# Scoring layer 1's first head group beside the last eight experts, and moving the second batch's norm one step later

## The diff under test

Step -1 of layer 1 is taken away. Group 8's sixteen scores go, two a unit, into units 26 to 33 (one between the gate and up products, one after them), into banks 6 and 7 and without packing; VectorE reduces them at the head of its unit, ahead of the hidden product. The first fills move from unit 22 to 21, the projection of group 8 to unit 22, that of group 9 to unit 23, the turns of group 8 to units 24 and 25, those of group 9 to units 30 and 31. The maxima of group 8 are turned after unit 33. The down product of unit 33 and its add, the statistics of the second batch and its root go to step 0, the root to GpSimd; ScalarE normalises the second batch in step 1, where the two fills now lie.

```diff
-ROOTS = ((0, 0), (0, 1), (1, 1), (2, 0), (2, 1), (3, 1))
-NEWTONS = ((1, 0), (3, 0))
-DVE_NORMS, POOL_NORMS = ((0, 0), (1, 1), (3, 1)), ((2, 1),)
+ROOTS = ((0, 0), (0, 1), (1, 1), (2, 0), (3, 1))
+NEWTONS = ((1, 0), (2, 1), (3, 0))
+DVE_NORMS = ((0, 0), (1, 1), (3, 1))
+LAST_DOWN_AT = 1
+ADDED_AT = (2, 3)
+SECOND_NORM_AT = (2, 4, 5, 6)
+SECOND_FILL_AT = ((8, 13), (8, 14))
+SCORED_FROM = FFN_FROM - 8
+NEXT_TURNED_IN = (30, 31)
...
 def score_tile(g, u):
     if g < GROUPS:
-        return u // TPB, u % TPB, SEQ, u % 2, 0
+        return u // TPB, u % TPB, SEQ, BANK_S1[u % 2], 0
+    if g == GROUPS:
+        return u // TPB, u % TPB, P * (u % TPB + 1), CHAIN[u % 2], 0
...
 # TensorE
+            def score_beside(n, k):
+                if SCORED_FROM <= n < FFN_FROM:
+                    scores(GROUPS, 2 * (n - SCORED_FROM) + k)
             def gate_up(n):
                 for k in range(2 * CH):
+                    if k == CH:
+                        score_beside(n, 0)
...
                     gate_up_part(n, k)
+                score_beside(n, 1)
...
             def scores(g, u):
+                if g == GROUPS and u == 2 * (NEXT_TURNED_IN[0] - SCORED_FROM + 1):
+                    pe.wait_ge(qT_taken, 2 * g + 3)
+                if g == GROUPS and u == 2 * (NEXT_TURNED_IN[0] - SCORED_FROM + 1) + 1:
+                    pe.wait_ge(kT_taken, 4 * g + 6)
...
-                    if layer and c == -1 and u in (0, 1):
-                        down(FFN_FROM - 2 + u)
+                    if m == GROUPS and u == LAST_DOWN_AT:
+                        down(FFN_FROM - 1)
...
-                if n == 22:
+                if n == 21:
                     for c in range(CH):
                         norm_to_features(2, 0, c)
-                if n in (24, 25):
-                    for j in range(2):
-                        project(GROUPS, n - 24, j)
-                if n == 28:
-                    turn_first(GROUPS)
-            for c in range(-1, GROUPS):
+                if n in (22, 23):
+                    for unit in range(2):
+                        for j in range(2):
+                            project(GROUPS + n - 22, unit, j)
+                if n in (24, NEXT_TURNED_IN[0]):
+                    turn_first(GROUPS + n // NEXT_TURNED_IN[0])
+                if n in (25, NEXT_TURNED_IN[1]):
+                    turn_second_q(GROUPS + n // NEXT_TURNED_IN[1])
+                    turn_second_k(GROUPS + n // NEXT_TURNED_IN[1])
+            for p in range(2):
+                turn_maxes(GROUPS, p)
+            down(FFN_FROM - 2)
+            for c in range(GROUPS):
                 attention_step(1, c)
...
 # VectorE, the expert units
                 context_of_last(n)
+                if n >= SCORED_FROM:
+                    for u in range(2):
+                        reduce(GROUPS, 2 * (n - SCORED_FROM) + u)
+                if n == FFN_FROM - 4:
+                    split_max(GROUPS, 0)
+                if n == FFN_FROM - 1:
+                    split_max(GROUPS, 1)
                 hidden(n)
...
+            add_down(FFN_FROM - 2)
+            for c in range(GROUPS):
                 attention_step(1, c)
 # VectorE, the attention step
-                    if layer and c == -1 and u == 10:
-                        variances(1)
-                        root(2, 1)
+                    if m == GROUPS and u in ADDED_AT:
+                        add_down(FFN_FROM - 1, (ADDED_AT.index(u),))
+                    if m == GROUPS and 4 <= u < 4 + TPB:
+                        if u == 4:
+                            dve.wait_ge(y_added, TPB * FFN_FROM)
+                        statistics(TPB + u - 4)
+                    if m == GROUPS and u == 8:
+                        variances(1)
+                        dve.wait_ge(var_ready, 6)
+                        estimate(1)
...
-                    if layer and c == 7 and u == 6:
-                        scale_down(FFN_FROM + 2)
+                    if layer and c in (1, 3, 7) and u == 6:
+                        scale_down(FFN_FROM + (1, 3, 7).index(c))
 # ScalarE
-                    if layer and c == -1 and u == 10:
-                        root(2, 1)
+                    if m == GROUPS + 1 and u in SECOND_NORM_AT:
+                        normalise(2, TPB + SECOND_NORM_AT.index(u))
...
+                if n == FFN_FROM - 1:
+                    act.activation(SD[:, TPB:], ident[:, 0:TPB], ACT.Exp)
+                    for p in range(2):
+                        take_mT(GROUPS, p)
                 hidden_hi(n)
 # GpSimd, the attention step
                     mask_probs(m, 2)
                     mask_probs(m, 3)
+                    if c == 0:
+                        root(2, 1)
...
-                if layer and c == -1:
-                    normalise(2, 1)
```

More of the change, by code:

```diff
@@ L74 @@
 FIRST_UNIT_AT = ((4, 7, 10, 15), (4, 8, 12, 15))
+FIRST_SPLIT_IN = ((5, 6), (2, 4))
 WEIGHTS_IN = (16, 17, 18, 19, 23, 24)
-ROOTS = ((0, 0), (0, 1), (1, 1), (2, 0), (2, 1), (3, 1))
-NEWTONS = ((1, 0), (3, 0))
-DVE_NORMS, POOL_NORMS = ((0, 0), (1, 1), (3, 1)), ((2, 1),)
+ROOTS = ((0, 0), (0, 1), (1, 1), (2, 0), (3, 1))
+NEWTONS = ((1, 0), (2, 1), (3, 0))
+DVE_NORMS = ((0, 0), (1, 1), (3, 1))
 DVE_TILES = (4, 8, 10)
-ACT_NORMS = ((0, 1), (1, 0), (2, 0), (3, 0), (3, 1))
+ACT_NORMS = ((0, 1), (1, 0), (2, 0), (2, 1), (3, 0), (3, 1))
 SHIFTS = ((0, 1), (2, 0), (3, 1))
+LAST_DOWN_AT = 1
+ADDED_AT = (2, 3)
+SECOND_NORM_AT = (2, 4, 5, 6)
+SECOND_FILL_AT = ((8, 13), (8, 14))
 NORM_AT = (7, 9)
@@ L108, in score_tile @@
     if g < GROUPS:
-        return u // TPB, u % TPB, SEQ, u % 2, 0
+        return u // TPB, u % TPB, SEQ, BANK_S1[u % 2], 0
+    if g == GROUPS:
+        return u // TPB, u % TPB, P * (u % TPB + 1), CHAIN[u % 2], 0
     pair, (head, qt, column, turn) = u // 8, PACKED[u % 8]
-    return 2 * pair + head, qt, P * (qt + 1), (5 * pair + turn) % 2, column
+    return 2 * pair + head, qt, P * (qt + 1), BANK_S1[(5 * pair + turn) % 2], column
 def turn_of(g, u):
-    if g < GROUPS:
+    if g <= GROUPS:
         return 16 * g + u, 16 * g + u - 1
@@ L125, in turn_from @@
     return [k for k in range(8 * (u // 8), 8 * (u // 8) + 8) if PACKED[k % 8][3] == PACKED[u % 8][3]
-            and u % 8 in FIRSTS] if g >= GROUPS else [u]
+            and u % 8 in FIRSTS] if g > GROUPS else [u]
 def run_from(g, u):
@@ L172, in project_bank, with maxes_bank @@
 def project_bank(g, unit):
-    return T0 if unit == 0 else T1 if g % GROUPS == 0 else T2
+    return T0 if unit == 0 else T1 if g in (0, GROUPS, GROUPS + 1, GROUPS + 2) else T2
+def maxes_bank(g, p):
+    return CHAIN[p] if g == GROUPS else T2
+SCORED_FROM = FFN_FROM - 8
+NEXT_TURNED_IN = (30, 31)
 def two_layers(nc, x, wqkv, bqkv, wo, bo, rope, mask, ident_in, router_w, router_b, ties, stream_w,
@@ L292, in two_layers @@
         var_ready, std_ready = sem("var_ready"), sem("std_ready")
-        rstd_ready, normed, normed_pool = sem("rstd_ready"), sem("normed"), sem("normed_pool")
+        rstd_ready, normed = sem("rstd_ready"), sem("normed")
         shift_ready, normed_act = sem("shift_ready"), sem("normed_act")
@@ L451, in norm_to_features @@
                     pe.wait_ge(routed, BATCH)
-                for names, s in ((DVE_NORMS, normed), (POOL_NORMS, normed_pool), (ACT_NORMS, normed_act)):
+                for names, s in ((DVE_NORMS, normed), (ACT_NORMS, normed_act)):
                     if (l, half) in names:
@@ L481, in project @@
                 if unit == 0 and j == 0:
-                    need(pe, qT_taken, 2 * g - 1 if i else 0)
+                    if g == GROUPS + 1:
+                        pe.wait_ge(qkv_taken, 4 * g - 2)
+                    elif g == GROUPS + 2:
+                        pe.wait_ge(mT_taken, 2 * GROUPS + 1)
+                    else:
+                        need(pe, qT_taken, 2 * g - 1 if i else 0)
                     if i in (0, TPB):
@@ L489, in project @@
                 if unit == 1 and j == 0 and i:
-                    need(pe, mT_taken, 2 * g - 2)
+                    if g != GROUPS + 1:
+                        need(pe, mT_taken, 2 * g - 2)
                     pe.wait_ge(qkv_taken, 4 * g)
-                    if layer and i == 1:
-                        pe.wait_ge(y_added, TPB * FFN_FROM)
                 col = GW * column_of(g)
@@ L516, in turn_first @@
                     pe.wait_ge(ident_r_ready, 1)
-                    pe.wait_ge(qkv_taken, 4 * g + 4)
+                    pe.wait_ge(qkv_taken, 4 * g + 4 + 4 * layer)
                 else:
                     pe.wait_ge(kT_taken, 4 * g)
-                if i == 2:
+                if g == GROUPS + 1:
+                    pe.wait_ge(s1_reduced, 16 * GROUPS + 2 * (NEXT_TURNED_IN[0] - SCORED_FROM + 1))
+                if g == GROUPS + 2:
+                    pe.wait_ge(qkv_taken, 4 * g + 4)
+                if i == 2 + layer:
                     features_there(norm_fill(2 * layer, 1, 0) + 1)
@@ L531, in turn_second_q @@
                 pe.wait_ge(kT_taken, 4 * g + 2)
```

(150 more changed lines are left out.)

2 lines of the change are left out of this document (removed).

## What the kernel has to compute

```python
x = x + _L0_attn_ref(_layernorm(x), Wq, bq, ...)          # 16 heads of 16, rope, softmax
x = x + _L0_ffn_ref(_layernorm(x), gate_weight, ...)      # shared expert + 16 experts, weighted
x = x + _L1_attn_ref(_layernorm(x), w_qkv, b_qkv, ...)    # the part that the change starts earlier:
    qkv = x @ w_qkv + b_qkv
    scores = jnp.einsum('bhqd,bhkd->bhqk', q, k) * d ** (-0.5)
    scores = jnp.where(causal, scores, -inf)
    attn = softmax(scores); out = attn @ v; out @ w_proj + b_proj
x = x + _L1_ffn_ref(_layernorm(x), gate_w, up_w, ...)     # 704 inner features
```

## The kernel as it stood

| what | before |
|---|---|
| time, median of 3 runs | 526.35 us (525.15 to 526.39) |
| profiled execution | 525.38 us, its span 523.7 us |
| granted TensorE clock | 0.996 |
| busy: PE, DVE, ACT, POOL | 96%, 69%, 63%, 50% of the span |
| chain that ended last | PE 81%, DVE 8%, ACT 4%, issue 3%, POOL 2% |

### One profiled run, no edit

One profiled execution on the slowest core, in us unless ns is written; L12 is line 12 of the kernel. 1 busy time (PEld: TensorE's weight loads), 2 busy tenths in 40 slices (PEclk: granted clock), 3 DMA queues, 4 the chain that ended last, 5 costly groups with the idle time before them and its releaser, 6 DMA issues.

```text
span 523.7 us, 9541 instructions
## 1 busy us (share of the span) xinstructions
PE 500.9 (96%) x3294; PEld 385.8 (74%) x3294; DVE 359.3 (69%) x973; ACT 331.5 (63%) x579; POOL 263.2 (50%) x305
## 2 busy tenths in 40 slices
PE   6999999999998999999999999989999999899997
PEld 5875665665654478888888988867777776568886
DVE  4887777777786567757666555888777778527632
ACT  4457778768668666564467354367777776776641
POOL 6346353422432155667887777543542223346781
PEclk9899999999999999999999999999999999999999
DMA  7300000000001012223333222300000000011231
GB/s 246 133 2 1 1 31 1 2 0 1 31 31 32 30 44 77 92 65 118 91 91 91 76 77 91 92 0 2 1 2 2 1 2 0 3 32 61 91 100 40
DMA packets 10558, 24.69 MB, mean 47 GB/s; under 512 B 1680, under 2 KB 3216, under 8 KB 10512
## 3 DMA queue, kind: packets, MB, share of 16 engines
q1 hardware_dynamic: 10512, 24.10, 14.8%
HBM read 23.04 MB, written 1.05 MB: 46 GB/s over the span
## 4 chain that ended last, share of the span: by engine, by line
PE 81%; DVE 8%; ACT 4%; issue 3%; POOL 2%; DMA 1%; SPq 0%; POOLq 0%; DVEq 0%; ACTq 0%
PE psum L439 15%; PE psum L441 15%; PE psum L440 15%; PE psum L570 10%; PE psum L604 9%; PE psum L583 9%; PE psum L506 5%; DVE maxes L957 2%; PE psum L445 2%; ACT probsT L1343 2%; DMA stage_qkv<-in_wqkv 1%; PE psum L558 1%; DVE xT_lo L892 1%; DVE resid L1180 1%; DVE masked_scores L962 1%
## 5 line engine op out<-in xcount | busy, mean ns | idle before, releaser
L1343 ACT ACTIVATE probsT<-psum 128x512 f32<-128x512 f32 (+1 forms) x216 | 123.0, 583 | 64.3 <-PE psum L583 62.5
L1538 POOL TENSOR_TENSOR we_lo<-stage_w,we_hi 128x768 fp32r<-128x768 f32 x46 | 85.2, 1853 | 66.0 <-ACT we_hi L1419 65.6
L957 DVE TENSOR_REDUCE maxes<-psum 128x1 f32<-128x512 f32 x128 | 85.8, 686 | 33.0 <-PE psum L570 31.7
L570 PE MATMUL psum<-kT,qT 128*128 128x512 f32 (+3 forms) x256 | 94.2, 400 | 6.0 <-DVE maxes L957 2.5
L583 PE MATMUL psum<-qT,kT 128*128 128x512 f32 (+3 forms) x256 | 89.4, 383 | 2.4 <-ACT probsT L1343 1.9
L962 DVE CUSTOM_DVE_ANT_0 masked_scores<-psum,causal_mask 128x512 f32<-128x512 f32 (+3 forms) x128 | 58.6, 488 | 23.3 <-PE psum L570 22.7
L439 PE MATMUL psum<-xT_hi,we_hi 128*128 128x512 f32 x184 | 73.7, 400 | 0.0
L441 PE MATMUL psum<-xT_hi,we_lo 128*128 128x512 f32 x184 | 72.6, 395 | 0.0
L570 PEld LDWEIGHTS psum<-kT,qT 128*128 128x128 f32 x256 | 44.6, 189 | 37.8 <-DVE maxes L957 21.7
L440 PE MATMUL psum<-xT_lo,we_hi 128*128 128x512 f32 x184 | 72.3, 393 | 0.0
L1631 POOL TENSOR_TENSOR h_lo<-probsT,h_hi 128x512 fp32r<-128x512 f32 x46 | 60.6, 1318 | 18.3 <-ACT h_hi L1442 18.3
(11 more groups left out here) (192 smaller groups left out, 1052.6 us busy)
## 6 DMA issues: line engine op xcount, KB each, us to landing
stage_w<-in_stream_w SPq DMA_DIRECT2D x46, 384.0 KB, 3.0
stage_qkv<-in_wqkv SPq DMA_DIRECT2D x2, 768.0 KB, 6.1
out<-resid SPq DMA_DIRECT2D x8, 128.0 KB, 2.5
b_qkv<-in_bqkv SPq DMA_DIRECT2D x2, 384.0 KB, 5.6
resid<-in_x SPq DMA_DIRECT2D x2, 256.0 KB, 4.5
resid<-in_x SPq DMA_DIRECT2D x1, 512.0 KB, 6.4
stage_wo<-in_wo SPq DMA_DIRECT2D x2, 256.0 KB, 5.6
b_o<-in_bo SPq DMA_DIRECT2D x2, 128.0 KB, 6.0
```

Of the source, the lines that this page charges most:

```text
L570: mm = pe.matmul(PS[:, BANK_S1[bank], column:column + keys], QT[g % 2][:, h // 2, qt * P:(qt + 1) * P], KT[g % 2][:, h, 0:keys], start=Tru ...
L957: dve.tensor_reduce(MX[g % 2][:, h, qt:qt + 1], got, AX.X, ALU.max).then_inc(s1_reduced, 1)
L1343: act.activation(PT[:, first:first + n, q0:SEQ], got, ACT.Exp, scale=SCALE).then_inc(exp_done, 1)
L1538: pool.tensor_tensor(WE[n % WRING][1][:, :], stage_w[n % 2][:, :], WE[n % WRING][0][:, :].bitcast(F32), ALU.subtract).then_inc(we_lo, 1)
```

## Timing with the edit

Run time stayed within half a per cent, down by 0.26%.

| what | before | after |
|---|---|---|
| time, median | 526.26 us (524.76 to 527.80, 20 runs) | 525.00 us (523.26 to 526.31, 20 runs) |
| profiled span | 523.7 us | 521.6 us |

The changed kernel is faster: its time is 0.9974 of the one before, with a 95% interval of 0.9963 to 0.9985, so 1.4 us of 526. The forecast was 2.6 us. Of the 2.1 us between the two spans 0.51 us lie ahead of the part that was changed (unit 21 starts at 275.10 us in one trace and at 274.59 us in the other); 1.5 us belong to the change. Executions of one kernel differ by up to 3 us, so differences under 1 us are read here from windows of the traces that are cut at the same pieces of work.

What follows compares the result with a forecast made beforehand. TensorE was taken as the limit where the change acts. The terms -12.5 + 7.4 + 1.2 + 1.3 gave -2.6 us, so 523.7 us, with a range of 520.6 to 527.0.

Steps and rivals of the forecast that it cites:

- the opening step: Last expert's gate and up products to layer 1's first transposed score: 5 us in place of 17.5, 12.5 us less.
- waiting at the handover to the attention: Before down product of expert 32: TensorE waits 1.2 us for its bank behind VectorE's work, counted within the 5 us.
- moved work in the units: TensorE's full units: scores 2.7 us, group 9's projection 2.6 us, seven groups of four transposes 2.1 us; 7.4 us added.
- price of 0.17 us a score: In TensorE's full units: sixteen scores, on average 0.17 us by their columns, 2.7 us in all.
- the units in which group 9's turned queries are awaited: Allowance of 1.2 us in these units; reductions stand ahead of the hidden product, but VectorE has room.
- steps 0 and 1 together: Attention: step 0 takes last expert's add and statistics, step 1 two fills and a normalise awaiting GpSimd's root; 1.3 us more.
- steps 2 and 3: Attention steps after step 1: the prediction's sum has no term for them.
- strongest way to the other side: Eight units each lose about 0.7 us, reductions delaying the down product; ends at 528.1 us. Slower by over 0.3%: chance 0.16.

Runs made afterwards that it cites:

- the late norm alone: Kernel before with only the second batch's root on GpSimd in step 0, its normalises on ScalarE and fills in step 1; 526.94 us, 1.0013 of it.

## Looking back

### Why the forecast had the right side and twice the size

The main cause of the measured gain: the opening step of layer 1, 17.49 us between the last expert's gate and up products and the first transposed score, was held up by VectorE, which was busy for 15.68 us of it. TensorE idled there for 2.33 us, in four waits that each ended with an operation of VectorE, and filled further waits with about 2.1 us of dummy transposes: with half of the dummies taken from the kernel before, the step had 1.03 us less of busy time and became only 0.20 us shorter, and the kernel took 526.15 us beside 526.36 us. The change carries the step's work into units where TensorE is full and leaves 4.61 us, 12.88 us less. 7.80 us of it come back as TensorE work inside the units, 1.56 us as idle there and 2.03 us in steps 0 to 3: 1.49 us are kept, and 1.4 us were measured. The late norm is no part of the gain: with it alone on the kernel before, the time was 526.94 us beside 526.41 us.

Point by point:

- The prediction said that TensorE bounds this part, that the opening step would shrink by 12.5 us to 5 us, with 1.2 us of waiting at the handover to the attention. It shrank by 12.88 us to 4.61 us, with 0.63 us of waiting, for VectorE's add as foreseen. The size is right. That TensorE is the limit holds for the units; the opening step itself was held up by VectorE.
- It counted 7.4 us of moved work in the units: sixteen scores, one projection, seven sets of four transposes. The busy time grew by 7.80 us. The total is near, in part by luck. The changed kernel has fifteen scores there (the last one stands at the handover, where the prediction had counted it already) and six more sets of transposes than before, which at the prediction's own prices is 6.95 us. Its price of 0.17 us a score does not come out of its row either: 0.23 us for 512 columns gives 0.14 us for the mean of 320. The units with two scores and no turns (26, 27, 29 and 32) grew by 0.54, 0.41, 0.34 and 0.40 us.
- It left TensorE's work in step 0 out of the sum: the down product of unit 33 comes in (1.44 us by the one of expert 31), and two fills (the turning of the normed second batch into features) and three sets of transposes leave. By luck they nearly cancel; the busy time of step 0 went from 14.26 to 13.66 us.
- It allowed 1.2 us for "the units in which group 9's turned queries are awaited". The place was right; the wait was 1.55 us, because VectorE takes the copy of these queries behind a split of maxima (1.29 us there, where its median is 0.17 us), a hidden product (0.69 us) and an add of a down product (1.65 us). With the copy put ahead of the add, the units lost this wait whole (65.46 in place of 67.01 us) and the kernel took 523.71 us.
- It allowed 1.3 us for steps 0 and 1 together. They cost 1.17 us: step 0 became 0.21 us shorter, though TensorE waits 0.88 us there for VectorE, which does the second batch's statistics first, and step 1 became 1.38 us longer. About 0.8 us of step 1 is the two fills themselves (0.4 us each), which only moved there from step 0; in another 0.24 us the first fill waits for ScalarE's fourth normalise.
- It put steps 2 and 3 at nothing, without a reason. This is the step that failed: they cost 0.86 us. In step 2 (0.58 us) the projection of the second batch waits 0.36 us for VectorE's low half of the second fill. With the late norm alone on the kernel before, steps 1 and 2 had the very lengths of the changed kernel, so these costs are the late norm's; beyond the fills and the two waits named, 0.57 us of them are not resolved. In step 3 (0.28 us) VectorE's split of the maxima takes 0.82 us in place of 0.17 us, beside a split of expert weights on GpSimd that the change moved to the end of step 2, and TensorE turns these maxima later; with the late norm alone, where GpSimd does nothing at that place, the step took 14.21 us as before.
- Its strongest way to the other side, 0.7 us lost in each of the eight units because a reduction stands ahead of the hidden product, did not happen. Apart from the one wait of 1.55 us the trace shows next to no idle TensorE in the units.

So the sum of -2.6 us stands against -1.49 us by the traces: -0.4 at the opening, +0.76 in the units (of it 0.4 work and 0.36 waiting), -0.13 in steps 0 and 1 and +0.86 in steps 2 and 3. Most of what it missed are waits that follow from the order in which VectorE and ScalarE take their work, and some of them stand in steps that it did not look at.

### What to carry to other kernels

Work moved out of a stage that waits into a stage that is full costs its whole length there, so the gain is only the waits that it leaves behind. Here about 4.4 us of waits stood in the opening step, dummies included, and 3.3 us of new idle stand elsewhere after the change (1.56 us in the units, 0.63 us at the handover, 1.1 us more in steps 0 to 3). Busy time can hold waits: thirteen dummy transposes looked like 1.03 us of work and were worth 0.20 us. When an engine works in order, look for what stands ahead of the one copy that the bound engine awaits: moving that copy by one place was worth as much as the whole change (1.55 us beside 1.49 us in the traces).

### What the runs showed of the hardware

VectorE's small op of the split of the maxima (128x8, line 1040 of the changed kernel) takes 0.16 to 0.18 us in 29 of its 32 places and 0.61, 0.82 and 1.29 us in three. The longest one and GpSimd's op at that time:

```profile
325.36 1.29 DVE L1040 TENSOR_SCALAR q_stack<-maxes 128x8 fp32r<-128x8 f32 x1
324.76 1.85 POOL L1620 TENSOR_TENSOR we_lo<-stage_w,we_hi 128x768 fp32r<-128x768 f32 x1 [0.91 <-ACT we_hi L1494]
```

GpSimd's op runs from 324.76 to 326.61 us, and VectorE's op, begun at 325.36, ends at 326.65 us, right behind it. The other two also begin beside a `tensor_tensor` of GpSimd and end 0.03 us behind it. The Trainium skill, in "SBUF — State Buffer", section "Who interferes with whom", says that a `tensor_scalar` can need the port pair that VectorE and GpSimd share, when its operands allow it, and that whichever began first holds it for its whole instruction. The trace agrees, with this 1.29 us. The second case, in step 3, has a counterpart:

```profile
390.70 1.84 POOL L1620 TENSOR_TENSOR we_lo<-stage_w,we_hi 128x768 fp32r<-128x768 f32 x1
391.75 0.82 DVE L1040 TENSOR_SCALAR q_stack<-maxes 128x8 fp32r<-128x8 f32 x1
```

In the kernel before with the late norm alone GpSimd has nothing to do at that place, and the op takes 0.17 us:

```profile
396.82 0.17 DVE L975 TENSOR_SCALAR q_stack<-maxes 128x8 fp32r<-128x8 f32 x1
```

No run took GpSimd's op away and left all else, so what it costs the changed kernel by itself stays open; in the kernel with the copy moved ahead of the add the 1.29 us were still there and TensorE's wait was gone.

The dummy transposes had a use after all. With all 26 taken from the opening step of the kernel before, the granted clock fell to 0.50, the lower level of 1.2 GHz, from about 346.5 to 356.3 us, after a stretch in which TensorE idled for 0.86, 0.42, 0.76 and 0.43 us between its products, and the kernel took 527.90 us beside 526.41 us; with 13 or 26 of them the clock stayed at 1.00. The changed kernel, which has none there, keeps 1.00 through the handover.

The start of the kernel is not the same in every execution. The granted clock is low for a short time, 0.58 from 15 to 18 us in the profile before and 0.50 from 22 to 24 us in the one without dummies, and unit 21 then starts at 275.10 and at 276.12 us, though the code up to there computes the same.
